# Attention with a lag of two tiles, a regrouped SyncE queue, and weights and row tiles in smaller pieces

**Profile.** How to read it: one execution, slowest core, us unless ns; L and a number is a source line. 1 busy time by engine, 2 the same in 40 slices (tenths; PEclk the granted TensorE clock), 3 DMA queues, 4 the chain that set the end, 5 groups by cost and what they waited for, 6 DMA issues and landing times.

```text
span 1615.0 us, 18572 instructions; the slowest of 8 cores (1607.5 to 1615.0 us)
## 1 busy us (share of the span) xinstructions
PE 1525.3 (94%) x7104; PEld 691.4 (43%) x7104; DVE 413.4 (26%) x592; ACT 240.6 (15%) x402; POOL 109.0 (7%) x239
## 2 busy tenths in 40 slices
PE   4988999988999699999999999999999999999996
PEld 1443444433444244444444444444444444444442
DVE  0113333223333232132222222223122223213122
ACT  0122222212222021101101101101101100100110
POOL 6000101011111020000000000000000000000000
PEclk9999999998999799999999999999999999999998
DMA  9997443366445759522022012013013003002002
GB/s 156 161 173 156 121 115 100 97 129 159 126 109 110 147 105 171 87 79 53 1 78 53 0 53 79 1 53 78 1 36 95 1 27 105 0 18 88 1 1 91
DMA packets 102071, 129.67 MB, mean 80 GB/s; under 512 B 72544, under 2 KB 72544, under 8 KB 100192
## 3 DMA queue, kind: packets, MB, share of 16 engines
q1 hardware_dynamic: 87296, 84.42, 19.3%
q0 software_dynamic: 14688, 44.05, 17.1%
HBM read 104.86 MB, written 41.94 MB: 91 GB/s over the span
## 4 chain that ended last, share of the span: by engine, by line
PE 87%; DMA 7%; DVE 2%; SPq 2%; issue 1%; POOL 1%; ACT 0%; DVEq 0%; POOLq 0%; ACTq 0%
PE PS L252 41%; PE PS L268 19%; PE PS L224 7%; PE PS L209 6%; PE PS L183 6%; PE PS L193 5%; PE PS L168 3%; DMA ybf<-xr 2%; DMA ET<-E 2%; SPq L452 2%; DMA wk<-wkt 2%; DMA xr<-ydram 1%; DVE xr L327 0%; DVE h L358 0%; DVE xr L365 0%
## 5 line engine op out<-in xcount | busy, mean ns | idle before, releaser
L252 PE MATMUL PS<-yT,w 128*128 128x512 bf16 x3072 | 664.4, 380 | 0.0
L252 PEld LDWEIGHTS PS<-yT,w 128*128 128x128 bf16 x3072 | 300.1, 98 | 363.0 <-issue 0.4
L268 PE MATMUL PS<-wd,h 128*128 128x512 bf16 x1536 | 332.8, 379 | 9.3 <-DVE h L358 9.3
L358 DVE TENSOR_TENSOR h<-PS,sg 128x512 bf16<-128x512 f32 x192 | 132.6, 691 | 487.7 <-PE PS L252 487.5
L306 ACT ACTIVATE sg<-PS 128x512 f32<-128x512 f32 x192 | 114.6, 597 | 843.8 <-PE PS L252 843.8
L268 PEld LDWEIGHTS PS<-wd,h 128*128 128x128 bf16 x1536 | 149.5, 98 | 192.5 <-issue 13.0
L224 PE MATMUL PS<-v,ET 128*128 128x512 bf16 x544 | 127.9, 391 | 44.4 <-DMA ET<-E 44.4
L209 PE MATMUL PS<-xT,qT 128*128 128x512 bf16 (+3 forms) x640 | 124.7, 348 | 0.0
L183 PE MATMUL PS<-xT,A 128*128 128x512 bf16 x512 | 121.2, 394 | 1.4 <-DVE B L314 1.4
L193 PE MATMUL PS<-B,xT 128*128 128x512 bf16 x512 | 115.7, 380 | 0.0
L406 POOL TENSOR_SCALAR ve<-mv 128x1 f32<-128x1 f32 x64 | 14.1, 221 | 1438.9 <-DVE mv L325 1438.9
(11 more groups left out here) (35 smaller groups left out, 328.3 us busy)
## 6 DMA issues: line engine op xcount, KB each, us to landing
xr<-x SPq DMA_DIRECT2D x32, 512.0 KB, 4.1
ydram<-xr SPq DMA_DIRECT2D x32, 512.0 KB, 2.8
xr<-ydram SPq DMA_DIRECT2D x32, 512.0 KB, 4.6
out<-xr SPq DMA_DIRECT2D x32, 512.0 KB, 3.5
w<-wgu POOLq DMA_DIRECT2D x24, 512.0 KB, 30.5
xT<-xt POOLq DMA_DIRECT2D x8, 1024.0 KB, 59.5
ybf<-xr POOLq DMA_DIRECT2D x32, 256.0 KB, 3.7
wd<-wdt POOLq DMA_DIRECT2D x6, 1024.0 KB, 40.1
```

What stands on the lines that cost most here:

```text
L252: mm = e.matmul(bank(2 * (hc % 2) + k), W[hc][:, k, dc, :], yT[n % 2][:, dc, :], start=dc == 0, stop=dc == ND - 1)
L268: mm = e.matmul(bank(p0 + h), hT[hc][:, i * P:(i + 1) * P], wd[hc // 4][:, hc % 4, h * 512:(h + 1) * 512], start=hc == 0, stop=hc == NH - 1)
L358: e.tensor_tensor(hT[hc][:], bank(2 * (g % 2) + 1), sg[g % 2][:], ALU.mult).then_inc(dve_h, 1)
```

**Timings so far.**

- time, median of 3: 1616.93 us (1616.34 to 1618.29)
- the profiled execution: 1616.61 us, span 1615.0 us
- TensorE busy: 1525.3 us, 94%
- VectorE, ScalarE, GpSimd busy: 413.4, 240.6, 109.0 us
- gate and up products L252, 3072 matmuls: 664.4 us busy
- down product L268, 1536 matmuls: 332.8 us busy, 9.3 us idle before
- P V L224, 544 matmuls: 127.9 us busy, 44.4 us idle before
- DMA: 129.67 MB, mean 80 GB/s

**Reference program.**

```
q, k, v = x@Wq, x@Wk, x@Wv
x = layernorm(x + softmax(causal(q@k^T) / 32) @ v @ Wo)
g, u = x@(w_gate/127)^T, x@(w_up/127)^T
x = layernorm(x + (silu(g) * u) @ (w_down/127)^T)
```

**Modification.** P V runs two tiles behind the scores, with three buffers each for E and ET. In SyncE's queue the row load of tile u comes directly ahead of the transpose of u, and the transpose of the first feed-forward input is cut into four, one behind each of the last four tiles. The weight products go by quadrants of 512 x 512, their weights loaded in halves in the order in which the quadrants need them. The feed-forward weights and later xT groups are issued one a step in GpSimd's program, no longer in bursts; two weight tiles (8 and 9) move to after the last P V, since their room now holds the third E and ET. The down product runs one half of its columns after the other, waits for h chunk by chunk, and VectorE adds the residual and takes statistics by halves; the row tiles of the feed-forward stage are loaded two ahead.

```diff
-NV = 17
-NW0 = 10
+NV = 18
+NE = 3
+LAG = 2
+NW0 = 8
...
-    nmax = at("nmax", 512, [P, 2], F32)
+    nmax = at("nmax", 512, [P, 4], F32)
...
-    wq = [at(f"wq{i}", R + 32 * KB + 2 * KB * i, [P, D], BF16) for i in range(ND)]
...
+    wq = [at(f"wq{i}", R + 32 * KB + 8 * KB * i, [P, ND, 512], BF16) for i in range(2)]
...
-    E = [at(f"E{i}", R + 130 * KB + 4 * KB * i, [P, S], BF16) for i in range(2)]
-    ET = [at(f"ET{i}", R + 138 * KB + 4 * KB * i, [P, NT, P], BF16) for i in range(2)]
-    w_off = ([18 * KB + 4 * KB * i for i in range(NW0)] + [R + 4 * KB * i for i in range(4)]
+    V = [at(f"v{i}", R + (96 + 2 * i if i < 17 else 146) * KB, [P, D], BF16) for i in range(NV)]
+    E = [at(f"E{i}", o * KB, [P, S], BF16) for i, o in enumerate((58 + 130, 58 + 134, 50))]
+    ET = [at(f"ET{i}", o * KB, [P, NT, P], BF16) for i, o in enumerate((58 + 138, 58 + 142, 54))]
...
-            for half in range(2):
+            for quad in range(4):
+                a, b = divmod(quad, 2)
+                first = (4 * p + quad) % 2 * 4
                 for kc in range(ND):
-                    if half == 0:
-                        e.wait_ge(l_in[kc], 16)
-                        e.wait_ge(r_in[kc], 16)
+                    if quad < 3 and kc % 2 == 0:
+                        e.wait_ge(l_in[a][kc // 2], 16)
+                        e.wait_ge(r_in[b][kc // 2], 16)
                     for i in range(4):
-                        for h in range(2):
-                            if kc == 0 and p + half > 0:
-                                e.wait_ge(dve_wp if h else act_wp, (2 * p + half - 1) * 4 + i + 1)
-                            c = (half * 4 + i) * P
-                            mm = e.matmul(bank(2 * i + h), lw[kc][:, c:c + P], rw[kc][:, h * 512:(h + 1) * 512],
-                                          start=kc == 0, stop=kc == ND - 1)
-                            if kc == ND - 1:
-                                mm.then_inc(pe_wp, 1)
+                        if kc == 0 and 4 * p + quad >= 2:
+                            done = 2 * (4 * p + quad - 2) + i // 2 + 1
+                            e.wait_ge(dve_wp if i % 2 else act_wp, done)
+                        mm = e.matmul(bank(first + i), lw[a][:, kc, i * P:(i + 1) * P], rw[b][:, kc, :],
+                                      start=kc == 0, stop=kc == ND - 1)
+                        if kc == ND - 1:
+                            mm.then_inc(pe_wp, 1)
...
+            e.wait_ge(et_in[u % NE], 16 * (u // NE + 1))
...
-            if u > 0:
-                attend(u - 1)
-        attend(NU - 1)
+            if u >= LAG:
+                attend(u - LAG)
+        for u in range(NU - LAG, NU):
+            attend(u)
...
-            e.wait_ge(yt_in[n % 2], 16 * (n // 2 + 1))
+            e.wait_ge(yt_in[n % 2], 16 * (n // 2 + 1 + (0 if n % 2 else 3)))
...
-                e.wait_ge(dve_h, (n + 1) * NH)
...
-                    e.wait_ge(dve_res, NU + v - 1)
-                for hc in range(NH):
-                    if v == 0 and hc % 4 == 0:
-                        e.wait_ge(wd_in[hc // 4], 16)
-                    for h in range(2):
+                    e.wait_ge(dve_dn, 2 * (v - 1))
+                for h in range(2):
+                    for hc in range(NH):
+                        if i == 0 and h == 0:
+                            e.wait_ge(dve_h, n * NH + hc + 1)
+                        if v == 0 and hc % 4 == 0:
+                            e.wait_ge(wd_in[hc // 4], 16)
                         mm = e.matmul(bank(p0 + h), hT[hc][:, i * P:(i + 1) * P],
                                       wd[hc // 4][:, hc % 4, h * 512:(h + 1) * 512],
                                       start=hc == 0, stop=hc == NH - 1)
-                mm.then_inc(pe_dn, 1)
...
+            for quad in range(4):
+                a, b = divmod(quad, 2)
+                for i in (0, 2):
+                    k = 4 * (4 * p + quad) + i
+                    e.wait_ge(pe_wp, k + 1)
+                    e.activation(dst[:, a * 4 + i, b * 512:(b + 1) * 512], bank(k % 8), AF.Copy,
                                  scale=INV_SQRT_DK if p == 0 else 1.0).then_inc(act_wp, 1)
...
-                e.wait_ge(et_in[es], 16 * (u // 2))
-            e.activation(E[es][:, 0:w], PS[:, 0:w], AF.Exp, bias=nmax[:, es:es + 1], scale=1.0,
+            if u >= NE:
+                e.wait_ge(et_in[es], 16 * (u // NE))
+            e.activation(E[es][:, 0:w], PS[:, 0:w], AF.Exp, bias=nmax[:, u % 4:u % 4 + 1], scale=1.0,
...
-        def layernorm(r, L):
+        def row_stats(r, sl, h):
+            return e.bn_stats(stats[:, sl, h, :], r[:, h * 512:(h + 1) * 512])
+
+        def normalise(r, L):
             sl = L % 2
-            e.wait_ge(dve_res, L + 1)
-            e.bn_stats(stats[:, sl, 0, :], r[:, 0:512])
-            e.bn_stats(stats[:, sl, 1, :], r[:, 512:1024]).then_inc(dve_st, 1)
...
+            e.wait_ge(dve_res, u + 1)
+            row_stats(r, u % 2, 0)
+            row_stats(r, u % 2, 1).then_inc(dve_st, 1)
+            normalise(r, u)
...
         for u in range(NU):
-            es = u % 2
             e.wait_ge(pe_sc, u + 1)
-            if u >= 2:
-                e.wait_ge(act_exp, u - 1)
-            e.reduce_max(nmax[:, es:es + 1], PS[:, 0:(u % NT + 1) * P], axis=AX.X,
+            if u >= 4:
+                e.wait_ge(act_exp, u - 3)
+            e.reduce_max(nmax[:, u % 4:u % 4 + 1], PS[:, 0:(u % NT + 1) * P], axis=AX.X,
                          negate=True).then_inc(dve_nmax, 1)
-            if u > 0:
-                attended(u - 1)
-        attended(NU - 1)
+            if u >= LAG:
+                attended(u - LAG)
+        for u in range(NU - LAG, NU):
+            attended(u)
...
-                e.wait_ge(pe_dn, v + 1)
                 e.wait_ge(xr_in[v % NXR], 16 * (-(-(NU - v % NXR) // NXR) + v // NXR + 1))
-                e.scalar_tensor_tensor(r[:], PS[:, p0 * 512:p0 * 512 + 1024], DEQ * DEQ, r[:],
-                                       ALU.mult, ALU.add).then_inc(dve_res, 1)
-                layernorm(r, NU + v)
+                for h in range(2):
+                    c = slice(h * 512, (h + 1) * 512)
+                    e.wait_ge(pe_dn, 2 * v + h + 1)
+                    e.scalar_tensor_tensor(r[:, c], bank(p0 + h), DEQ * DEQ, r[:, c],
+                                           ALU.mult, ALU.add).then_inc(dve_dn, 1)
+                    e.wait_ge(dve_dn, 2 * v + h + 1)
+                    st = row_stats(r, v % 2, h)
+                st.then_inc(dve_st, 1)
+                normalise(r, NU + v)
...
-        for i in range(ND):
-            e.dma_start(out=wq[i][:], in_=wqt_d.ap()[i]).then_inc(wq_in[i], 16)
-            e.dma_start(out=wk[i][:], in_=wkt_d.ap()[i]).then_inc(wk_in[i], 16)
-        for i in range(ND):
-            e.dma_start(out=wv[i][:], in_=wvt_d.ap()[i]).then_inc(wv_in[i], 16)
-            e.dma_start(out=wo[i][:], in_=wo_d.ap()[i]).then_inc(wo_in[i], 16)
+        def load_half(w, src, done, a):
+            for i in range(4):
+                e.dma_start(out=w[a][:, 2 * i:2 * i + 2, :], in_=src.ap()[a, i]).then_inc(done[a][i], 16)
+
+        for i in range(4):
+            e.dma_start(out=wq[0][:, 2 * i:2 * i + 2, :], in_=wqt_d.ap()[0, i]).then_inc(wq_in[0][i], 16)
+            e.dma_start(out=wk[0][:, 2 * i:2 * i + 2, :], in_=wkt_d.ap()[0, i]).then_inc(wk_in[0][i], 16)
+        load_half(wk, wkt_d, wk_in, 1)
+        load_half(wq, wqt_d, wq_in, 1)
+        load_half(wv, wvt_d, wv_in, 0)
+        load_half(wo, wo_d, wo_in, 0)
+        load_half(wo, wo_d, wo_in, 1)
+        load_half(wv, wvt_d, wv_in, 1)
...
-        load_xt(4)
-        load_xt(5)
-        for hc in range(NW0):
-            load_w(hc)
...
-            if u == NT:
+            if u in (4, 6):
+                load_xt(u // 2 + 2)
+            if u >= 8 and u < 16:
+                load_w(u - 8)
+            if u in (NT, NT + 2):
                 e.wait_ge(pe_sc, NT)
-                load_xt(6)
-                load_xt(7)
-                for i in range(4):
-                    load_w(14 + i)
+                load_xt(6 + (u - NT) // 2)
+            if u in (NT + 4, NT + 5, NT + 6, NT + 7):
+                load_w(14 + u - NT - 4)
             if u == NU - 4:
                 e.wait_ge(pe_proj, q_index(NB - 1, ND - 1) + 1)
-                for i in range(4):
-                    load_w(NW0 + i)
-            if u > 0:
-                attended(u - 1)
+            if u >= NU - 4:
+                load_w(10 + u - (NU - 4))
+            if u >= LAG:
+                attended(u - LAG)
         e.wait_ge(pe_sc, NU)
         load_wd(0)
         load_wd(1)
-        attended(NU - 1)
+        for u in range(NU - LAG, NU):
+            attended(u)
         e.wait_ge(pe_att, NU)
+        load_w(8)
+        load_w(9)
...
-            es = u % 2
+            es = u % NE
             e.wait_ge(act_exp, u + 1)
-            if u >= 2:
-                e.wait_ge(pe_att, u - 1)
+            if u >= NE:
```

(167 more changed lines are left out.)

**Predicted.** The prediction took TensorE to bound the kernel nearly everywhere, so gains came from its idle time and half-speed stretches. It summed 54 + 9.6 + 9.3 + 2 = 75 us to a forecast of 1543 us, between 1533 and 1562.

**Effect.** Run time went down by 3.3%.

The kernel takes 1563.3 us (1563.2 to 1566.0), 0.9672 of the time before (95% interval 0.965 to 0.9694): 53 us faster, and just past 1562, the upper end of the forecast range. Two further executions, in which the cores of one die ran at a lower clock than the others, took 1725.8 and 1823.4 us; the times in this document are of executions without such a die. The profiled execution's span went from 1615.0 to 1561.8 us on its slowest core; the eight cores lie between 1552.5 and 1561.8.

A forecast was written before the change was run, and what follows sets the result against it.

The forecast's parts named there:

- The three smaller gains: Outside attention: projections start 9.6 us earlier, 9.3 us of feed-forward waits for the last h go, about 2 us at the end.
- one link: Attention stage: a bf16 store landing after 22.93 us holds a row buffer, delaying SyncE's next load and the transpose behind it.
- The size of the term: Attention stage: of the 57 us between 514.6 and 458 us, 54 expected back, waits and slow clock together.
- Weight products by quadrants: Kernel start: weight pairs land each 3.29 us, so projections begin at 71.7 instead of 81.31, a gain of 9.6 us.
- Waiting for h chunk by chunk: Feed-forward stage: the down product waits tile by tile, so the 9.3 us of waits for the last h go.
- Halves and the earlier row load at the end: Kernel end: VectorE's last row tile starts late and takes 1.24 us for its residual; about 2 us gained.
- the crossing into the feed-forward stage: From attention's end to the first feed-forward block: the forecast counted 0 us of loss.

**Why the prediction was right in its sum and wrong in its end.**

**The main cause of the gain.** The kernel got 53 us faster because P V no longer waits for transposed probabilities: the 44.4 us of such waits, with the slow clock after them, made the attention stage 514.6 us long, and it now takes 461.7. The prediction had 54 us for this and the trace shows 52.9: 41 us of TensorE's idle time and 12 us of busy time, which went from 470.3 to 458.3 as the granted clock of the stage rose from 0.95 to 1.00. The three smaller gains, 22.2 us together, were eaten by a new loss of 22.3 us at the end of attention.

**What made those waits.** Weight loads issued in bursts slowed the transposes and the row stores beside them. With the bursts and the lag of one both put back, P V waited 29.3 to 32.5 us a core and the kernel took 1579.6 us, against 1541.6 with both changed (and the crossing mended, below). With the bursts alone put back P V waited 0.8 to 4.1 us; with the lag of one alone, 6.5 to 11.6. Spread loads and the second step of slack thus cover the same loss, and their gains must not be added. A third part, the cut of the first feed-forward transpose into four, was never undone alone. In the kernel before, SyncE's queue spent 25.90 us on issuing it in one piece (start us, us, what), and the longest of P V's waits, 15.2 us until 544.9, stands behind it:

```profile
511.92 25.90 SPq L452 DMA_TRANSPOSE yT<-ybf  x1
...
538.97 1.52 SPq L460 DMA_TRANSPOSE ET<-E  x1
```

With bursts, lag and row order undone and the cut kept, P V still waited 36.2 to 39.1 us a core, against 40.2 to 44.9 in the kernel before, so with the bursts still there the cut by itself took off only a few us.

**Where the mechanism was too narrow.** The prediction blamed, in the main, one link: a bf16 store of rows, 22.93 us behind weight loads in one queue, holds a row buffer, so that SyncE's next load and the transpose behind it wait. That link is real, but by itself it was worth little. With bursts and lag of one in place and only the order of the row loads changed, so that a transpose waits for stores one tile older, the store left the critical chain and the kernel gained 9.2 us (1588.8 to 1579.6). The transposes had taken the store's place: 17.84 and 19.42 us beside the bursts where they took 4.12 and 3.73 behind the store. The size of the term came out right because it was counted from all idle time in the stage, not from that link.

**The terms that held.** Weight products by quadrants, with a pair of weight tiles landing each 3.29 us, were to start the projections 9.6 us earlier; it was 10.2 (81.31 to 71.10). In part that is luck: the prediction had landings set the pace up to the last quadrant but one, but the first pair was there at 9.02 us in place of 12.40, and from 19.38 on TensorE waited for no weight. Waiting for h chunk by chunk was to give 9.3 us; a block went from 125.60 to 124.32, 10.2 over eight. Halves and the earlier row load at the end were to give 2 us; the time after the last matmul went from 13.9 to 12.1.

**The step that failed.** The prediction counted the transpose of the first feed-forward input, cut in four, only as something removed, and put the crossing into the feed-forward stage at nothing, without a reason. The fourth piece stood behind a row store that waits for P V two tiles back, so it was issued at 521.64, 11 us before TensorE needed it, and 0.65 us before two loads of 1 MB each. It took 30.03 us; TensorE stood still for 19.2 us and then lost 3.1 us more in a block of 85.94 instead of 82.88 us. With those two loads issued later and nothing else touched, the same piece landed in 5.6 us and the kernel took 1541.6 us, 1.4 from the forecast 1543. So the sum was right for all it counted, though not each term for the reason given, and the 22 us that it missed are this one transfer beside two loads.

The Trainium skill, page "DMA: Bandwidth & Descriptors", section "Queues, rings and completion order", says that a DMA engine goes round the queues that have work, one packet at a time. That would make a transpose, whose packets are small, fall behind when a bulk load sits in another queue. The trace agrees: from 525 to 540 us, while the piece and the two loads were in flight, GpSimd's queue and SyncE's moved 359 packets each, 2.16 MB in the one and 0.09 MB, some 250 bytes a packet, in the other. With the loads moved away SyncE's queue moved 976 packets in the 5 us from 525 to 530. The order of packets inside one DMA engine is not in the trace.

**A remedy that was only half of one.** Issuing the fourth piece a tile earlier took its wait away on all cores and still gave 1578.3 to 1584.4 us. TensorE then needed weight 8, which the change had moved to the end of attention to make room for a third pair of buffers, 20 us sooner, and it came late on some cores (a wait of 35.5 us on the slowest), while others ended at 1539 us. The stall had not hidden a delay of that size: in the changed kernel weight 8 landed 13 to 24 us after its issue on all cores, here after 12 to 13 on five and 52 to 56 on three. Nor was it the place behind the two loads, which on the slowest core had landed 2 us after weight 8 was issued. Of the 16 parts in which that load reports, 13 had landed there after 11 us, and the last after 56. What held single parts on some cores is open; in the three runs with the two loads issued later, 24 cores in all, it did not occur.

**What to carry to other kernels.**

When a change moves a transfer, price it by the wait of its latest piece: when it is issued, when its reader arrives, and what else is in flight between the two; a landing time read in a quiet stretch did not hold here beside bulk loads (5.6 us became 30.03). Two remedies for one wait need not add up, so undo each alone and both together before crediting either. And when a stall goes, look at once at what is due behind it, which is now needed sooner.

**What the runs showed that was not expected.**

A transpose beside bulk loads was slowed far more than its usual time suggests: the probabilities' transposes went from a median of 3.7 us to 17.84 and 19.42, the 128-row piece of the feed-forward input from 5.6 to 30.03. The cores of one execution, running the same program, differed by 38 us (1538.8 to 1576.8): 35.5 us of it is the wait for one weight tile, and that tile was late by a few of its 16 parts only. With the two loads out of the way the cores agreed within 1 us.
